# Attention stage of a fused four-layer kernel: VectorE adds the output and takes its moments ahead of the routing; GpSimd makes powers ahead of its divisions

### What is the reference?

```python
# third layer: attention within a block, 8 heads of 32
q = split_heads(h @ Wq.T + bq); k = split_heads(h @ Wk.T + bk); v = split_heads(h @ Wv.T + bv)
scores = jnp.where(mask, -jnp.inf, jnp.einsum('bhqd,bhkd->bhqk', q, k) * scale)
attn = jax.nn.softmax(scores, axis=-1)
out = jnp.einsum('bhqk,bhkd->bhqd', attn, v)
...
return out @ Wo.T + bo
# fourth layer: 2 of 32 experts for each token
sel = jax.nn.sigmoid(xt @ expert_sel.T)
sel_val, sel_idx = jax.lax.top_k(sel, TOP_K)
...
x = x + _L1_gnn_ref(_layernorm(x, axis=-1), adj, ...)
x = x + _L1_ffn_ref(_layernorm(x, axis=-1), ...)
```

### What was edited?

VectorE's list in a turn gets `add_residual`, `moments` and `reciprocals` ahead of `route`. GpSimd's list gets `deviations` ahead of `divide`. The instructions themselves and the lists of the other engines stay.

```diff
@@ GpSimd, turn(s, parity)
                         if has(s, 3):
                             residual(s + 3, 1 - parity)
+                        if has(s, 0) or has(s, 3):
+                            deviations(s, slice(0 if has(s, 0) else 1, 2 if has(s, 3) else 1))
                         if has(s, 1):
                             divide(s + 1, 1 - parity)
-                        if has(s, 0) or has(s, 3):
-                            deviations(s, slice(0 if has(s, 0) else 1, 2 if has(s, 3) else 1))
@@ VectorE, turn(s, parity)
                             largest_scores(s + 1)
                         if has(s, -2):
                             settle(s - 2, parity)
-                        if has(s, -1):
-                            route(s - 1)
-                        if has(s, 1):
-                            reciprocals(s + 1)
                         if has(s, 0):
                             add_residual(s)
                         if has(s, 0) or has(s, 3):
                             moments(s, parity)
+                        if has(s, 1):
+                            reciprocals(s + 1)
+                        if has(s, -1):
+                            route(s - 1)
                         if has(s, 2):
                             add_bias(s + 2, parity)
```

### What did one profiled run look like?

The page is one execution under the profiler, slowest core; times in us unless marked ns, Lnnn a source line. Parts: engine busy times, 40 slices in busy tenths (PEclk is TensorE's granted clock), DMA queues, the critical chain, the costliest instruction groups (busy, mean ns, idle before and its releaser), DMA issues. The chain is left out here.

```text
span 4602.9 us, 187025 instructions
## 1 busy us (share of the span) xinstructions
PE 3579.2 (78%) x74352; PEld 2599.9 (56%) x74353; DVE 2723.8 (59%) x8453; ACT 1666.3 (36%) x4580; POOL 1809.9 (39%) x2149
## 2 busy tenths in 40 slices
PE   6888888888888884388888888888885888886940
PEld 4666555555566553256655656555553666665830
DVE  5655555566665553767676676766332666664633
ACT  2444343344444441123332223322222767662210
POOL 2333222222333222745454454544112555551036
PEclk8888888888888887599999999989887999998975
DMA  2333333333333334255655556455443111113544
GB/s 81 106 108 112 120 122 110 112 111 108 106 106 111 119 121 136 77 162 163 186 146 175 165 158 189 146 151 147 144 136 73 54 52 55 50 51 104 190 155 148
DMA packets 686611, 559.87 MB, mean 122 GB/s; under 512 B 231680, under 2 KB 587136, under 8 KB 686464
## 3 DMA queue, kind: packets, MB, share of 16 engines
q1 hardware_dynamic: 674176, 524.76, 37.5%
q0 software_dynamic: 12288, 33.57, 2.1%
HBM read 295.47 MB, written 262.67 MB: 121 GB/s over the span
## 5 line engine op out<-in xcount | busy, mean ns | idle before, releaser
L534 PE MATMUL a_ps<-a_wqkvg,a_x1nT 128*128 128x512 f32 x1024 | 544.6, 694 | 0.0
L694 POOL TENSOR_TENSOR a_rnorm<-a_ss,minus_half 128x16 f32<-128x16 f32 x64 | 185.6, 2900 | 647.3 <-DVE a_ss L859 647.3
L1489 ACT ACTIVATE c_uu<-c_ps 128x128 f32<-128x128 f32 x512 | 141.3, 276 | 801.4 <-PE c_ps L1268 801.4
L534 PEld LDWEIGHTS a_ps<-a_wqkvg,a_x1nT 128*128 128x128 f32 x1024 | 225.6, 227 | 269.1 <-issue 269.1
L1570 POOL TENSOR_TENSOR c_decay<-c_far,c_to_end 128x384 f32<-128x384 f32 (+2 forms) x192 | 149.5, 804 | 456.0 <-DVE c_q_mix L1673 397.4
L1251 PE MATMUL c_ps<-c_uu,c_k_mix 32*32 32x64 f32 x12288 | 266.2, 238 | 63.5 <-ACT c_uu L1489 45.6
L687 POOL TENSOR_TENSOR a_rstd<-a_var,minus_half 128x2 f32<-128x2 f32 x64 | 44.5, 695 | 588.7 <-DVE a_var L744 588.7
L635 ACT ACTIVATE a_tanh<-a_ps 128x512 f32<-128x512 f32 x256 | 152.1, 594 | 316.3 <-PE a_ps L534 316.3
L1251 PEld LDWEIGHTS c_ps<-c_uu,c_k_mix 32*32 32x32 f32 x12288 | 175.2, 113 | 135.3 <-issue 135.2
L577 PE MATMUL a_ps<-a_pT,a_qk 128*128 128x256 f32 x1024 | 237.5, 385 | 0.0
L1061 DVE TENSOR_TENSOR b_x_sys<-b_x_sys,b_prod_d 128x93 f32<-128x93 f32 (+15 forms) x248 | 225.3, 909 | 3.4
(11 more groups left out here) (361 smaller groups left out, 9435.6 us busy)
## 6 DMA issues: line engine op xcount, KB each, us to landing
scratch_kqT<-a_kqT SPq DMA_DIRECT2D x128, 512.0 KB
c_kqT<-scratch_kqT SPq DMA_DIRECT2D x128, 512.0 KB, 4.1
scratch_vs<-a_vs SPq DMA_DIRECT2D x64, 512.0 KB
c_vs<-scratch_vs SPq DMA_DIRECT2D x128, 256.0 KB, 4.3
c_far<-scratch_reach SPq DMA_DIRECT2D x256, 96.0 KB, 2.2
e_tile_x<-scratch_sorted_x SPq DMA_DIRECT2D x160, 128.0 KB, 2.1
scratch_sorted_y<-e_tile_y SPq DMA_DIRECT2D x40, 512.0 KB, 3.0
scratch_gate<-a_gate SPq DMA_DIRECT2D x64, 256.0 KB
```

What stands on the lines that cost most here:

```text
L534: last = mm(ps[:, u, bank], x1nT[:, u, k], wqkvg[:, n, k], start=k == 0, stop=k == 1)
L694: chain.done(g.tensor_tensor(rnorm[:, u], ss[:, u], c["minus_half"][:, 0:2 * H], ALU.pow))
L1489: a.activation(uu[:, t, block_cols(k)].rearrange("p (g d) -> p g d", d=DK), solved[:, k], ACT.Copy).then_inc(uu_ready.sem, 1)
```

### What were the times without the change?

| | |
|---|---|
| median of 3 runs | 4621.52 us |
| profiled execution | 4604.68 us, span 4602.9 us |
| mean granted TensorE clock | 0.884 |
| TensorE matmul busy | 3579.2 us (78%) |
| VectorE busy | 2723.8 us (59%) |
| ScalarE busy | 1666.3 us (36%) |
| GpSimd busy | 1809.9 us (39%) |

### What was expected?

The prediction took the attention stage's four-engine turn as the bound: 6.9 us plus about 5.2 us gives about 12.1 us, 2.2 more, or 139 us over 63 turns. Forecast 4760 us, 8 times in 10 between 4705 and 4810.

### Did it help?

New time over old: 1.0422, so slower.

The changed kernel takes 4817.63 us (median of 4 runs, 4810.23 to 4826.29) against 4620.27 us: a ratio of 1.0422, with a 95% interval of 1.0383 to 1.046. It is slower by 197 us, and the time lies 8 us above the upper end of the range. (The 4620.27 us are the median with a fourth run of the kernel before.)

The account below looks back on a forecast made before the run.

Parts of the forecast that it names:

- The change puts everything in series: Attention turn, output product to scores: VectorE's wait, addition and moments, reciprocals, routing, then ranks take 6.9 us instead of 4.15.
- Scores to output product, about 5.2 us: Rest of the attention turn: scores, maximum, settling, weighing and a copy take about 5.2 us, before 5.85 us.
- A turn becomes about 12.1 us, 2.2 more: Attention stage: each turn lengthens by 2.2 us to about 12.1 us, 139 us over 63 turns.
- Some 0.2 for GpSimd now running beside it: VectorE's routing in the attention turn: some 0.2 us added to its 2.82 us for GpSimd running beside it.
- The powers ahead of the division: GpSimd's list in the attention turn: powers no longer stand behind the divisions, so ScalarE normalizes early.
- The way to the other side: Attention stage: if late ranks did not hold scores, ScalarE's shift wait goes, some 110 us, for 4510 us; faster 0.06.

### Why the forecast had the series of waits and missed the clock

The forecast was slower, 4760 us with an upper bound of 4810 us; measured were 4817.63 us.

**The main cause.** In every turn TensorE's queue holds the rank matmuls, which need VectorE's routing, ahead of the next block's scores. Before, VectorE routed while it waited for the output product; the change makes it wait first (3.31 us idle) and then add, take moments and route in series. So TensorE's weight loads pause 3.5 us for the routing (its matmuls 3.1 us), and the attention stage's turn grows from 9.88 to 12.88 us, which over 63 turns is 189 of the 197 us. VectorE's new order alone, with GpSimd in its old one, made the kernel 1.0251 times as long as before (4733.0 us). With the rank matmuls moved behind the next scores the whole change took 4721.71 us, so about half of the loss hangs on this queue position (with the clock that came back, 0.89 against 0.84); of the rest the trace shows that the values' bias still stands behind the routing on VectorE, and that the settling of rows waits for the later ranks (0.61 us in the turn shown).

**"The change puts everything in series", 6.9 us from output product to scores: held.** At full clock it is 6.91 us (3812.59 to 3819.50). That the sum came out was partly luck, as two errors inside it cancelled: the routing takes 3.49 us and not 3.02, and the scores start 0.1 us after it, not 0.5.

**Scores to output product, about 5.2 us: held at full clock only.** It is 4.90 us in a turn at full clock (3819.50 to 3824.40) and 6.62 us in one at half clock (3805.97 to 3812.59).

**"A turn becomes about 12.1 us, 2.2 more": this is the step that failed, and the missing term is TensorE's clock.** The 12.1 us were the 6.9 and the 5.2 us added up, with durations from a stage whose granted clock was 0.97, and nothing was put down for a change of the clock. In the changed kernel it is 0.84: after one idle stretch of 3.5 us the granted clock fell to 0.50 and the transposes of the probabilities took 1.97 us, after another of the same length it stayed at 1.00 and they took 1.09 us. Six matmuls of constant data put into that stretch, with everything else of the change in place, gave a clock of 1.00, a turn of 11.79 us and 4742.75 us, so the clock costs 1.09 us a turn, 69 us over 63 turns (75 us between the two medians). The same shows in the changed kernel itself: 8 of its turns take 11.8 us, nearly all others 12.7 to 14.2 us. With the clock held at 1.00 the time lay inside the forecast's range; the 69 us that the sum left out put it outside. By the Trainium skill, page "TensorE: Matmul & The Clock Gate", section "Part 1: The HAM clock gate", the gate has two levels, 1.2 and 2.4 GHz, set by how busy the engine has been; the trace agrees, with rows at 0.50 and 1.00 and the same transposes 1.8 times as long at the lower. At full clock the forecast's 12.1 us were 0.3 us too high.

**"Some 0.2 for GpSimd now running beside it": too small.** The routing copies two values per partition into the weights, which now takes 0.75 us, and casts two expert numbers, which takes 1.01 us (0.32 and 0.16 us in the mean before); they end with the two halves of GpSimd's multiply, at 3803.9 and 3804.9 us. The 2.82 us of routing in the sum came from one turn, in which a third such cast, of the chosen experts, took 0.74 us beside GpSimd's addition of the bias; in the turn before it took 0.15 us and the routing 2.28 us. So copies beside GpSimd were already long there, and the reordering moved and lengthened them. With that multiply cut to a sixteenth of its elements, which leaves the other probabilities unscaled, both fell to 0.17 us or less, the routing from 3.49 to 2.09 us, the turn to 10.65 us and the kernel to 4664.23 us. That gain of 2.23 us a turn has 1.40 us of routing in it and the rest most likely by way of the clock, which rose to 0.96 as TensorE idled less; that last part was not run by itself. By the Trainium skill, page "SBUF — State Buffer", section "Who interferes with whom", VectorE's copies and casts can run in a mode that takes the port pair shared with GpSimd, and whichever engine issues first holds it for the whole instruction. The long rows agree: a copy of two values per partition takes 0.75 us and ends when the half of the multiply beside it ends.

**The powers ahead of the division.** I counted them as a gain for ScalarE, and ScalarE's wait for the shift did shrink, from 1.8 to 0.4 us a turn; but the loss in the turn lay elsewhere. Alone this half cost 34 us (1.0073): the division then waits for the moments, and TensorE waits for the division. On top of VectorE's half it costs more, 79 us by 197 minus 118, because the powers delay the division until it covers two copies of the routing instead of one (3.49 against 2.86 us), and TensorE's idle stretch grows from 2.85 to 3.47 us.

**The way to the other side**, 4510 us if the late ranks did not hold up the scores, did not come about: even where they no longer did, the kernel took 4721.71 us.

What stays open is the exact split: the short division and the filler both raise the clock, so their gains overlap. With the short division 0.77 us a turn (10.65 minus 9.88) remains, with what is left of the clock's cost in it; as the short division was not run in the old order, which it would shorten too, this is not the price of the order alone.

### What carries over to other kernels?

Before an in-order engine's steps are swapped, ask what each step's wait was hiding: a step that fills a wait can cost nothing where it stands and up to its whole length behind it. When a forecast opens a new idle stretch on TensorE, price the matmuls behind it at half clock too, and give the range room for both. When two engines that hold each other up are reordered, lay their rows side by side again: a tiny copy on VectorE can last until the GpSimd instruction beside it ends.

### What did the runs show of the hardware?

- TensorE's clock did not fall after every idle stretch: in two turns in a row of the changed kernel the pauses of the weight loads were 3.47 and 3.48 us (of the matmuls 3.07 and 3.09), and the granted clock behind them was 0.50 and 1.00. With VectorE's half alone they were 2.85 us in the turn shown, and the stage's mean clock was 0.91.
- Matmuls whose product nobody reads made the changed kernel faster, from 4817.63 to 4742.75 us, because they kept the clock up (1.00). Four more of them cost 45 us of that again, as they outlasted the wait.
- Not every GpSimd instruction held VectorE up. Beside the 0.72 us of the powers a cast of VectorE took 0.16 us (3802.86, with VectorE's half alone); beside each 1.02 us half of the division a copy or cast took 0.75 to 1.01 us.
